# Graph attention kernel on 8 cores: one row block less shared with GpSimd in the third context, and one exponential moved behind the next features' high parts

## The chip, the cores and the metric

The kernel runs on the eight cores of one Trainium2 chip. Each core works on two graphs of 512 nodes and exchanges nothing with the others. The metric is the time of one execution on the device, in microseconds, of the slowest core. Before the change it is 268.84 us, the median of three runs (268.66 to 269.13).

## The reference, cut to what matters

There are sixteen graphs with a 512 x 384 matrix `x` and a 512 x 512 adjacency each. Two blocks follow one another, each added to its input:

```
h = relu(layernorm(x))
x = x + L0(h, adj)          # two layers of edge-scored attention
h = relu(layernorm(x))
x = x + L1(h, adj)          # one soft attention layer

# a layer of L0
u     = left scores above and on the diagonal, right scores below   (h W_left^T, h W_right^T against h, / sqrt(H))
e     = exp(u) * adj
ctx   = (e / (sum(e) + 1e-10)) @ (h W_lin^T + b_lin)
h     = relu(layer_norm(ctx) * ln_a + ln_b)
```

Scores, values and contexts are fp32 products. The kernel splits every fp32 operand into a high part (rounded to the form that TensorE takes fast) and a low part (the rest), and multiplies three times: high by high, high by low, low by high.

## The kernel before, in words

**Stages.** A core goes through six stages `s`. Stages 0 to 3 are the two edge-scored layers of its two graphs (graph `s % 2`), stages 4 and 5 the soft layer. A stage makes the features (transposes of `xhat` into PSUM banks "t", then `ht_hi` and `ht_lo`), the left and right mixed keys "ml" and "mr" (`mix`), the scores in four row blocks J, the weights `td` (mask, exponential, times the adjacency), their parts `d_hi` and `d_lo`, the values "hl" with parts `hl_hi` and `hl_lo`, and the context "c" of the stage in four row blocks b. Context q is computed one stage later: context 2 lies within stage 3, context 3 behind stage 3's scores and behind the first values of stage 4.

**Order of the work.** It is written out by hand: every engine has its own list of instructions and takes them strictly in that order, each behind the semaphore waits that stand in front of it. There is no scheduler. TensorE's list (`block.tensor`) is in stage 3: "ml", context 2, "mr", the scores of row blocks 0 and 1 (`edge_scores_first`), the values "hl" of stage 3, the scores of block 2, the transposes for stage 4, the scores of block 3. Then all of `ht_lo` of stage 4 is waited for, `values(4, "hl", 0)` runs (four row blocks, each opened by the bias product of line 791), then `context(3)`, `soft_scores(4)`, `values(4, "hr", 1)` and so on.

**Waits of TensorE that matter here.** `edge_scores(3, 3)` waits until row block 1 of stage 3 is masked (`masked`, by VectorE's `mask_of(3, 1)`). `values(4, "hl", 0)` waits for the three `ht_lo`. `context(3)` waits for `value_low(3, "hl", 3)`, that is for the last of the four `hl_lo` that GpSimd writes, then for a free bank, then for the low parts of the weights.

**ScalarE's list in stage 3** (line 628 on): the high parts of "ml", the split of a weight matrix, `context_rows(2)` (the context scaled by the row sum, into `xhat`), the high parts of "mr", `shared_norms(2)` (line 576), `exp_of(3, 0)`, `pre_norm(4)`, `exp_of(3, 1)` (line 537), three `feature_hi(4, k)` (line 506), `weight_hi_of(3, 0)` and `(3, 1)` (line 566), the four `values_hi(3, "hl")` (line 520), and then `exp_of(3, 2)` and `(3, 3)`.

**GpSimd's list in stage 3**: one weight split (line 391), `scale_and_shift(2, b)` for the shared blocks (lines 433 and 435), `weights_of(3, 0)` and `weights_of(3, 1)` (line 410: `td` times the adjacency, behind the exponential), `weights_lo(3, 0)` and `(3, 1)` (line 404), the four `values_lo(3, "hl")` (line 398), and then six operations of weight splits (line 391).

**VectorE's list in stage 3**: the low parts of "ml", `edge_rows(2)` (statistics of the context), the chain of `edge_scale()`, in which `centre(2, b)` (line 1162: subtract the mean, times the gain) and the low parts of "mr" (line 1305) are placed by hand between small steps; `residual(2)`, which finishes the norm (`affine`, line 1167), adds to `xres` (line 1173) and takes statistics, block by block, with `mask_of(3, 0)` inside; `pre_scale`, `pre_norm(4)` (line 1120), `mask_of(3, 1)` (lines 1350 to 1360), one value with bias (line 1331), `ht_lo` (line 1289), `mask_of(3, 2)`, `mask_of(3, 3)`, `weight_by_dve(3, 2)` and `(3, 3)` (line 1382), one low part of a value, the two `d_lo` of line 1387, three more low parts.

**Shared row blocks.** `SHARED[q]` names the row blocks of context q whose norm isn't done by VectorE alone: for them ScalarE applies mean and scale (`context_norm`) and GpSimd gain and bias (`scale_and_shift`); VectorE waits for `shifted` before it adds such a block to `xres`. For the other blocks VectorE does `centre` and `affine`.

Of the kernel before, what the change touches and what calls it, by code (L numbers as in the profile page):

```python
# [32 lines left out]
NB = S // P  # L33
# [64 lines left out]

SHARED = {2: [2, 3], 3: [3], 5: [0, 1]}


def shared_number(q, b):

    return [(s, c) for s in SHARED for c in SHARED[s]].index((q, b)) + 1


def gnn_kernel(nc, x_in, adj_in, adjt_in, w_in, vec_in, lnab_in, out):
    with ExitStack() as ctx:  # L110
# [138 lines left out]
        def count(s, k, per=NB):  # L249
            return s * per + k + 1  # L250

        def job(name, s, k=0):

            return JOBS[name, s, k] + 1

        def bank(name, s, k=0):
            return ring[JOBS[name, s, k] % 4]
# [15 lines left out]
        def w_number(s, slot):  # L273
            return 3 * (s // 2) + slot
# [5 lines left out]
        def weights_done(s, J):  # L280

            return count(s, J) - sum((s, J) > d for d in DVE_WEIGHTS)
# [89 lines left out]
        def _(pool):  # L372
# [15 lines left out]
            def split_w(n):  # L388
                pool.wait_ge(w_hi_done, w_splits(n))
                for k in range(NC):  # L390
                    pool.tensor_tensor(w_lo[:, n % 3, k, :], stage_of(n)[:, k, :], w_hi[:, n % 3, k, :].bitcast(F32),  # L391
                                       ALU.subtract).then_inc(w_lo_done, 1)
# [35 lines left out]
            def scale_and_shift(q, b):  # L428

                gain, bias = (V_LN_A, V_LN_B) if q < 4 else (V_GAMMA, V_BETA)  # L430
                block = rows_of[q][:, b, :]
                pool.wait_ge(normed_act, shared_number(q, b))
                pool.tensor_tensor(block, block, vec[:, gain, :], ALU.mult).then_inc(scaled, 1)
                pool.wait_ge(scaled, shared_number(q, b))
                pool.tensor_tensor(block, block, vec[:, bias, :], ALU.add).then_inc(shifted, 1)
# [9 lines left out]
            for s in range(4):  # L445
# [10 lines left out]
                if s == 3:  # L456
                    split_w(w_number(s + 1, 0))
                    for b in SHARED[2]:
                        scale_and_shift(2, b)
# [12 lines left out]
            mask_adj(0)  # L472
            for b in SHARED[3]:
                scale_and_shift(3, b)
# [17 lines left out]
        def _(act):  # L492
# [8 lines left out]
            def feature_hi(s, k):  # L501
                if s in (2, 3):
                    act.wait_ge(ht_pre, count(s - 2, k, NC))
                else:
                    act.wait_ge(ring_full, job("t", s, k))
                act.activation(ht_hi[s % 2][:, k, :], bank("t", s, k)[:, :], ACT.Relu).then_inc(ht_hi_done, 1)
# [27 lines left out]
            def exp_of(s, J):  # L534
                if s < 4:
                    act.wait_ge(masked, count(s, J))
                    act.activation(td[:, J, 0:S], td[:, J, 0:S], ACT.Exp).then_inc(exp_done, 1)  # L537
                else:
                    act.wait_ge(minus_ready, count(s - 4, J))
                    if (s, J) >= (4, 2):  # L540

                        act.wait_ge(turned, count(s - 4, J) - 2)
                    act.activation(exps[:, J % 2, :], score[J][:, :], ACT.Exp, scale=ROOT_H, bias=minus_mx[:, J:J + 1],
                                   accum_out=exp_total[:, J:J + 1]).then_inc(exp_done, 1)
# [12 lines left out]
            def weight_hi_of(s, J):  # L557
                if (s, J) in DVE_WEIGHTS:
                    act.wait_ge(weight_done_dve, DVE_WEIGHTS.index((s, J)) + 1)
                else:  # L560
                    act.wait_ge(weight_done, weights_done(s, J))
                if s == 5 or (s, J) == (4, 0):

                    act.wait_ge(ring_full, job("c", s - 1, NB - 1 if s == 4 else J))
                w = S if s < 4 else DW
                act.activation(d_hi[:, J, 0:w], td[:, J, 0:w], ACT.Copy).then_inc(weight_hi, 1)  # L566
# [12 lines left out]
            def shared_norms(q):  # L579

                act.wait_ge(context_scaled, q + 1)
                for b in SHARED[q]:
                    context_norm(q, b).then_inc(normed_act, 1)
# [36 lines left out]
            for s in range(4):  # L620
                x = s % 2
                if s > 0:
                    exp_of(s - 1, 2)
                    exp_of(s - 1, 3)
                    weight_hi_of(s - 1, 2)
                    weight_hi_of(s - 1, 3)
                mixed_hi_of(s, "ml")
                if s == 1:
                    split_w(w_number(s + 1, 0))
                if s == 3:  # L630
                    split_w(w_number(s + 1, 0))
                    context_rows(2)
                    mixed_hi_of(s, "mr")
                    shared_norms(2)
                    exp_of(s, 0)
                    pre_norm(4, xhat)
                    exp_of(s, 1)
                    for k in range(NC):
                        feature_hi(s + 1, k)
                    weight_hi_of(s, 0)  # L640
                    weight_hi_of(s, 1)
                    values_hi(s, "hl", hl_hi[x])
                    continue
                mixed_hi_of(s, "mr")
                if s == 1:
                    split_w(w_number(s + 1, 1))
                if s == 0:
                    pre_norm(1, xfirst1)
                else:
                    context_rows(s - 1)  # L650
                    act.wait_ge(context_scaled, s)
                    for b in range(NB):
                        context_norm(s - 1, b).then_inc(xhat_ready, 1)
                exp_of(s, 0)
                exp_of(s, 1)
                weight_hi_of(s, 0)
                weight_hi_of(s, 1)
                if s > 0:
                    values_hi(s, "hl", hl_hi[x])
                for k in range(NC):  # L660
                    feature_hi(s + 1, k)
                if s == 1:
                    split_w(w_number(s + 1, 2))
                if s == 2:
                    round_biases()
# [39 lines left out]

            for b in SHARED[5]:
                act.wait_ge(context_scaled, 4 + b + 1)
# [338 lines left out]
        def _(dve):  # L1046
# [129 lines left out]
            def residual(q):  # L1176

                normed, added = {}, {}
                own = [b for b in range(NB) if b not in SHARED[q]]
                last = None  # L1180
# [249 lines left out]
            for s in range(4):  # L1430
                if s > 0:
                    mask_of(s - 1, 2)
                    mask_of(s - 1, 3)
                    if s == 3:
                        weight_by_dve(2, 3)
                mixed_lo_of(s, "ml")
                if s == 3:
                    edge_rows(2)
                    scaling = edge_scale()
                    for b in range(NB // 2):  # L1440
                        next(scaling)
                        centre(2, b)
                    next(scaling)
                    mixed_lo_of(s, "mr", [0])
                    next(scaling)
                    next(scaling)
                    mixed_lo_of(s, "mr", [1])
                    finish(scaling)
                    for b, last in enumerate(residual(2)):
                        if b == 1:  # L1450
                            mixed_lo_of(s, "mr", [2])
                        if b == 3:
                            mask_of(s, 0)
                    scaling = pre_scale(last)
                    for b in range(3):
                        next(scaling)
                        values_bias(s, "hl", V_LIN + s // 2, [b])
                    finish(scaling)
                    pre_norm(4, xhat)
                    mask_of(s, 1)  # L1460
                    values_bias(s, "hl", V_LIN + s // 2, [NB - 1])
                    features(s + 1)
                    continue
                if s == 0:
                    mirror_adj(0)
                mixed_lo_of(s, "mr")
                if s == 1:
                    mirror_adj(1)
                if s == 0:

                    dve.wait_ge(vec_loaded[0], 32)
                else:
                    edge_rows(s - 1)
                    finish(edge_scale())
                mask_of(s, 0)
                mask_of(s, 1)
                if s > 0:
                    values_bias(s, "hl", V_LIN + s // 2)
                features(s + 1)
                if s == 2:  # L1480
                    biases_lo()
# [77 lines left out]
```

## Time and profile before

| | us |
|---|---|
| median of the runs | 268.84 (268.66 to 269.13) |
| the profiled execution, its time | 268.75 |
| its span on the slowest core (core 7) | 267.2 |
| spans of the eight cores | 266.1 to 267.2 |
| PE busy on core 7 | 248.7 (93%) |
| DVE, ACT, POOL busy | 169.8, 110.0, 122.2 |
| chain that ended last, by engine | PE 84%, DVE 5%, issue 4%, DMA 4%, ACT 1% |

PE is TensorE, DVE is VectorE, ACT is ScalarE and POOL is GpSimd. The span runs from the first to the last instruction of a core; the time of the execution is 1.55 us longer than the slowest span. All times of the trace are counted from the span's start. Two matmuls follow each other closer than one lasts, since they are pipelined: 0.17 to 0.18 us from start to start for 384 columns, where one is shown with 0.34 us. In a row "x3" means three instructions merged, the duration then runs from the start of the first to the end of the last, and the bracket tells how long the engine was idle before them and who released it.

### The profile page before, as it was taken

The numbers are of one execution on the slowest core, as the hardware profiler recorded it, in microseconds if no ns is written. First come the engines' busy times: TensorE is split into PE (matmuls) and PEld (weight loads), VectorE is DVE, ScalarE is ACT, GpSimd is POOL, SyncE is SP. The second block draws the span as 40 slices with busy tenths as digits, with TensorE's granted clock in tenths as the row PEclk, the third lists the DMA queues.
The fourth block names the chain that finished last, engine by engine and source line by source line (L and its number), as shares of the span: only waits on it lengthen the run. The fifth ranks groups of instructions, "written<-read, shape, count | busy, mean of one in ns | idle before, by whom it ended". The sixth has DMA issues, their size and how long they took to land.

```text
span 267.2 us, 4911 instructions; the slowest of 8 cores (266.1 to 267.2 us)
## 1 busy us (share of the span) xinstructions
PE 248.7 (93%) x1438; PEld 235.3 (88%) x1438; DVE 169.8 (64%) x508; ACT 110.0 (41%) x201; POOL 122.2 (46%) x136
## 2 busy tenths in 40 slices
PE   5899899999999999999999999999999999999910
PEld 5798699889999889999898998999998999999900
DVE  1648824345758233759447987838958667755895
ACT  2362315652276422374723218722545554324110
POOL 2198007744069800075630717994329544502460
PEclk9999999999999999999999999999999999999995
DMA  5998003924000300000030000000000000000302
GB/s 126 252 311 270 7 4 111 349 84 126 2 2 0 88 2 0 1 4 0 0 91 1 0 0 2 1 0 2 0 1 5 0 0 2 1 2 0 118 31 88
DMA packets 8697, 13.94 MB, mean 52 GB/s; under 512 B 736, under 2 KB 7136, under 8 KB 8672
## 3 DMA queue, kind: packets, MB, share of 16 engines
q1 hardware_dynamic: 8240, 13.05, 15.9%
q10 hardware_dynamic: 432, 0.59, 0.9%
q8 instruction: 12, 0.20, 0.3%
q14 instruction: 13, 0.11, 0.1%
HBM read 12.06 MB, written 1.57 MB: 51 GB/s over the span
## 4 chain that ended last, share of the span: by engine, by line
PE 84%; DVE 5%; issue 4%; DMA 4%; ACT 1%; DVEq 0%; SPq 0%; ACTq 0%
PE ring L717 15%; PE ring L719 15%; PE ring L718 15%; PE score L718 6%; PE score L719 6%; PE score L717 6%; PE ring L774 3%; PE ring L773 3%; PE ring L777 3%; PE ring L898 2%; DMA td<-in_w 2%; PE ring L791 2%; PE score L987 1%; DMA xres<-in_x 1%; DVE ht_lo L1289 1%
## 5 line engine op out<-in xcount | busy, mean ns | idle before, releaser
L410 POOL TENSOR_TENSOR td<-td,adjt 128x512 f32<-128x512 f32 x13 | 16.6, 1292 | 63.4 <-ACT td L537 63.4
L404 POOL TENSOR_TENSOR d_lo<-td,d_hi 128x512 fp32r<-128x512 f32 (+1 forms) x22 | 30.2, 1391 | 15.0 <-ACT d_hi L566 15.0
L719 PE MATMUL ring<-w_hi,ht_lo 128*128 128x384 f32 x96 | 32.4, 337 | 0.0
L717 PE MATMUL ring<-w_hi,ht_hi 128*128 128x384 f32 x96 | 32.3, 337 | 0.0
L718 PE MATMUL ring<-w_lo,ht_hi 128*128 128x384 f32 x96 | 32.2, 336 | 0.0
L717 PE MATMUL score<-mix,ht_hi 128*128 128x384 f32 (+1 forms) x96 | 29.9, 311 | 0.0
L719 PE MATMUL score<-mix,ht_lo 128*128 128x384 f32 (+1 forms) x96 | 29.6, 308 | 0.0
L718 PE MATMUL score<-mix,ht_hi 128*128 128x384 f32 (+1 forms) x96 | 29.6, 308 | 0.0
L1305 DVE TENSOR_TENSOR mix<-ring,mix 128x512 fp32r<-128x512 f32 x24 | 15.8, 686 | 21.0 <-ACT mix L513 20.8
L717 PE MATMUL ring<-hl_hi,d_hi 128*128 128x386 f32 x84 | 28.7, 341 | 0.0
L719 PE MATMUL ring<-hl_hi,d_lo 128*128 128x386 f32 x84 | 28.5, 340 | 0.0
L718 PE MATMUL ring<-hl_lo,d_hi 128*128 128x386 f32 x84 | 28.5, 339 | 0.0
L391 POOL TENSOR_TENSOR w_lo<-w_stage,w_hi 128x384 fp32r<-128x384 f32 x21 | 21.3, 1041 | 5.9 <-ACT w_hi L499 5.9
L566 ACT ACTIVATE d_hi<-td 128x512 fp32r<-128x512 f32 (+1 forms) x24 | 15.7, 667 | 17.0 <-POOL td L410 9.0
L513 ACT ACTIVATE mix<-ring 128x512 fp32r<-128x512 f32 x24 | 13.5, 599 | 21.5 <-PE ring L719 16.0
L572 ACT ACTIVATE xhat<-ring,small 128x384 f32<-128x384 f32 x16 | 9.3, 582 | 23.3 <-DVE small L1140 23.3
L717 PEld LDWEIGHTS score<-mix,ht_hi 128*128 128x128 f32 x96 | 18.1, 188 | 0.3
L718 PEld LDWEIGHTS score<-mix,ht_hi 128*128 128x128 f32 x96 | 18.0, 188 | 0.1
L719 PEld LDWEIGHTS ring<-w_hi,ht_lo 128*128 128x128 f32 x96 | 18.0, 188 | 0.0
L718 PEld LDWEIGHTS ring<-w_lo,ht_hi 128*128 128x128 f32 x96 | 18.0, 188 | 0.0
L717 PEld LDWEIGHTS ring<-w_hi,ht_hi 128*128 128x128 f32 x96 | 18.0, 188 | 0.0
L719 PEld LDWEIGHTS score<-mix,ht_lo 128*128 128x128 f32 x96 | 18.0, 188 | 0.0
(185 smaller groups left out, 630.6 us busy)
## 6 DMA issues: line engine op xcount, KB each, us to landing
w_stage<-in_w SPq DMA_DIRECT2D x7, 576.0 KB, 4.7
adjt<-in_adjt SPq DMA_DIRECT2D x2, 1024.0 KB, 8.2
xres<-in_x SPq DMA_DIRECT2D x6, 192.0 KB, 9.5
vec<-in_vec SPq DMA_DIRECT2D x1, 960.0 KB, 9.9
out<-xres SPq DMA_DIRECT2D x1, 768.0 KB, 3.6
out<-xres SPq DMA_DIRECT2D x4, 192.0 KB, 1.9
adjt<-in_w SPq DMA_DIRECT2D x1, 576.0 KB, 10.9
vec<-in_vec SPq DMA_DIRECT2D x1, 576.0 KB, 9.5
```

The costliest lines, as they stand in the source:

```text
L391: pool.tensor_tensor(w_lo[:, n % 3, k, :], stage_of(n)[:, k, :], w_hi[:, n % 3, k, :].bitcast(F32), ALU.subtract).then_inc(w_lo_done, 1)
L404: pool.tensor_tensor(d_lo[:, J, 0:w], td[:, J, 0:w], d_hi[:, J, 0:w].bitcast(F32), ALU.subtract).then_inc(weight_lo, 1)
L410: pool.tensor_tensor(td[:, J, 0:S], td[:, J, 0:S], adjt[s % 2][:, J, :], ALU.mult).then_inc(weight_done, 1)
L513: act.activation(hi[:, k, :], bank(name, s, k)[:, :], ACT.Copy).then_inc(mixed_hi, 1)
L566: act.activation(d_hi[:, J, 0:w], td[:, J, 0:w], ACT.Copy).then_inc(weight_hi, 1)
L572: act.activation(rows_of[q][:, b, :], bank("c", q, b)[:, 0:H], ACT.Copy, scale=rden[:, b:b + 1]).then_inc(context_read, 1)
L717: pe.matmul(dst, a[0], b[0], start=start, stop=False)
L718: pe.matmul(dst, a[0], b[1], start=False, stop=False)
L719: return pe.matmul(dst, a[1], b[0], start=False, stop=stop)
L773: pe.matmul(bank(name, s, c)[:, :], w[0], high, start=k == 0, stop=False)
L774: pe.matmul(bank(name, s, c)[:, :], w[1], high, start=False, stop=False)
L1305: dve.tensor_tensor(lo[:, k, :], bank(name, s, k)[:, :], hi[:, k, :].bitcast(F32), ALU.subtract).then_inc(mixed_lo, 1)
```

## The change

In context 2 row block 2 is no longer shared: VectorE centres it and applies gain and bias, and ScalarE and GpSimd have one block (3) instead of two. In ScalarE's list of stage 3 the exponential of row block 1 goes behind the three high parts of stage 4's features.

```diff
-SHARED = {2: [2, 3], 3: [3], 5: [0, 1]}
+SHARED = {2: [3], 3: [3], 5: [0, 1]}
...
                     shared_norms(2)
                     exp_of(s, 0)
                     pre_norm(4, xhat)
-                    exp_of(s, 1)
                     for k in range(NC):
                         feature_hi(s + 1, k)
+                    exp_of(s, 1)
                     weight_hi_of(s, 0)
                     weight_hi_of(s, 1)
                     values_hi(s, "hl", hl_hi[x])
...
                 if s == 3:
                     edge_rows(2)
                     scaling = edge_scale()
-                    for b in range(NB // 2):
+                    for b in range(NB - 1):
                         next(scaling)
                         centre(2, b)
                     next(scaling)
```

## Rows read from the trace of the kernel before

**Rows 1.** Waits of PE from 120 us on: total, times, longest
```profile
PE ring L791 <- DVE ht_lo L1289: 1.0, 3, 0.6
```
**Rows 2.** Chain that ended last, 156 to 176 us: start, us, what
```profile
161.15 0.59 ACT ht_hi L506
...
163.04 0.69 DVE ht_lo L1289
...
164.19 0.41 PE ring L791
```
**Rows 3.** Timeline of PE: start, us, line, operation; two stretches of core 7
```profile
159.26 1.47 PE L898 MATMUL ring<-ident,xhat 128*128 128x128 f32 x12
160.67 0.41 PE L717 MATMUL score<-mix,ht_hi 128*128 128x384 f32 x1
...
171.30 0.38 PE L717 MATMUL ring<-hl_hi,d_hi 128*128 128x386 f32 x1
```
**Rows 4.** Timeline of PE, the same place one stage earlier
```profile
117.45 1.47 PE L898 MATMUL ring<-ident,xhat 128*128 128x128 f32 x12
118.68 0.42 PE L717 MATMUL score<-mix,ht_hi 128*128 128x384 f32 x1
```
**Rows 5.** Timeline of ACT, 160 to 167 us
```profile
160.62 0.63 ACT L537 ACTIVATE td<-td 128x512 f32<-128x512 f32 x1 [1.33 <-DVE td L1360]
161.15 1.55 ACT L506 ACTIVATE ht_hi<-ring 128x512 fp32r<-128x512 f32 x3
162.58 1.16 ACT L566 ACTIVATE d_hi<-td 128x512 fp32r<-128x512 f32 x2
163.62 1.77 ACT L520 ACTIVATE hl_hi<-pt 128x384 fp32r<-128x384 f32 x4
165.28 1.15 ACT L537 ACTIVATE td<-td 128x512 f32<-128x512 f32 x2
```
**Rows 6.** Timelines of PE and ACT, stage 5's transposes and high parts
```profile
198.37 1.47 PE L898 MATMUL ring<-ident,xhat 128*128 128x128 f32 x12
```
```profile
200.00 1.58 ACT L506 ACTIVATE ht_hi<-ring 128x512 fp32r<-128x512 f32 x3 [0.88 <-PE ring L898]
```
**Rows 7.** Timeline of DVE, 127 to 172 us
```profile
127.76 1.02 DVE L1382 TENSOR_TENSOR td<-td,adjt 128x512 f32<-128x512 f32 x1 [0.83 <-ACT td L537]
...
141.94 0.61 DVE L1162 SCALAR_TENSOR_TENSOR xhat<-xhat,moments,vec 128x384 f32<-128x384 f32 x1
...
143.96 0.69 DVE L1305 TENSOR_TENSOR mix<-ring,mix 128x512 fp32r<-128x512 f32 x1 [0.39 <-ACT mix L513]
...
146.53 1.14 DVE L1167 SCALAR_TENSOR_TENSOR xhat<-xhat,small,vec 128x384 f32<-128x384 f32 x2
...
150.41 1.28 DVE L1173 SCALAR_TENSOR_TENSOR xres<-xhat,xres 128x384 f32<-128x384 f32 x1 [0.51 <-POOL xhat L435]
...
159.97 0.56 DVE L1360 SCALAR_TENSOR_TENSOR td<-score,adjn 128x384 f32<-128x384 f32 x1
...
166.02 2.69 DVE L1382 TENSOR_TENSOR td<-td,adjt 128x512 f32<-128x512 f32 x2 [0.58 <-ACT td L537]
...
169.12 2.29 DVE L1387 TENSOR_TENSOR d_lo<-td,d_hi 128x512 fp32r<-128x512 f32 x2
```
**Rows 8.** Timeline of POOL, 155 to 172 us
```profile
161.39 1.29 POOL L410 TENSOR_TENSOR td<-td,adjt 128x512 f32<-128x512 f32 x1 [6.14 <-ACT td L537]
163.37 2.53 POOL L404 TENSOR_TENSOR d_lo<-td,d_hi 128x512 fp32r<-128x512 f32 x2 [0.69 <-ACT d_hi L566]
165.85 5.01 POOL L398 TENSOR_TENSOR hl_lo<-pt,hl_hi 128x384 fp32r<-128x384 f32 x4
```
**Rows 9.** Timeline of POOL, the same four operations a stage earlier
```profile
120.06 3.68 POOL L398 TENSOR_TENSOR hl_lo<-pt,hl_hi 128x384 fp32r<-128x384 f32 x4
```
**Rows 10.** Timelines of POOL and PE on core 0, in front of context 3
```profile
165.24 5.00 POOL L398 TENSOR_TENSOR hl_lo<-pt,hl_hi 128x384 fp32r<-128x384 f32 x4
```
```profile
170.60 0.42 PE L717 MATMUL ring<-hl_hi,d_hi 128*128 128x386 f32 x1
```

## The prediction

> **What bounds the kernel now.** I read the page first: PE is busy for 93% of the span and makes up 84% of the chain that ended last, so a change counts only where it lengthens or shortens a hole in PE's stream. The second view is the list of PE's waits: from 120 us on there is a single line, three waits on `ht_lo` of 1.0 us in all, the longest 0.6 [rows 1]. That longest one lies in the stretch of the change. The chain shows its parts [rows 2]: ACT starts the first `ht_hi` of stage 4 at 161.15, DVE ends the last `ht_lo` at 163.04 + 0.69 = 163.73, and PE's values of stage 4 begin at 164.19. The third view is the timeline of each engine from 140 to 180 us, for what stands ahead of that wait, and for what is nearly late without showing as a wait. POOL is what is nearly late: its four `hl_lo` end at 165.85 + 5.01 = 170.86 [rows 8], and context 3, which needs the last of them, starts on PE at 171.30 [rows 3].
>
> **How nearly.** On core 0 POOL ends at 165.24 + 5.00 = 170.24 and PE starts context 3 at 170.60 [rows 10], 0.36 us later, and that first matmul is shown with 0.42 us where the stream's have 0.34, as the first one behind the wait of [rows 2] is (0.41). So 0.36 us is about what it takes from POOL's last write through the remaining semaphore waits to the matmul. Core 7 has 0.44, so its slack is 0.08 us. Context 3 is already bound by POOL within a tenth of a microsecond, though no view calls it a wait.
>
> **Part one, the sharing.** ACT loses one `context_norm` and POOL one `scale_and_shift`; both engines were idle soon after (POOL for 6.14 us ahead of 161.39 [rows 8]), so that alone gives nothing. DVE gains a `centre` of 0.61 us (141.94) and an `affine` of 1.14 / 2 = 0.57 us, and loses the wait of 0.51 us on POOL and the stretch of the add behind it, 1.28 against some 0.57 for a like operation, 0.71 us [rows 7]. The `centre` lies in the scale chain, where DVE stood idle for 0.39 us ahead of the second low part of "mr" [rows 7]; with the small step that moves ahead of that wait it adds next to nothing to the chain: I take 0, between -0.15 and +0.6. The first low part of "mr" comes 0.6 us later, and its cover is PE's left scores of block 1, which run first. Net on DVE: 0.57 - 0.51 - 0.71 = -0.65 us, and a few tenths more if its other operations are no longer stretched. So `mask_of(3, 1)`, which ends at 159.97 + 0.56 = 160.53 [rows 7], ends at about 159.8.
>
> What waited for that mask? PE's scores of block 3: they start 160.67 - 159.26 = 1.41 us behind the first transpose, and one stage earlier the same pair is 118.68 - 117.45 = 1.23 us apart [rows 3, 4]. So 0.18 us of hidden wait goes. It is not paid out, because PE then stands before `ht_lo` all the same, and `ht_lo` hangs on the transposes.
>
> **Part two, the moved exponential.** It is one ACT instruction and issues no DMA; it is moved past three ACT instructions and no queue but ACT's. In front of it, the first `ht_hi` starts at 161.15, behind the exponential of 160.62 [rows 5]. Without an exponential in the way, stage 5 has 200.00 - 198.37 = 1.63 us from the first transpose to the first `ht_hi` [rows 6]; here that gives 159.26 + 1.63 = 160.89, so the three `ht_hi`, the three `ht_lo` and the start of stage 4's values come 0.26 us earlier, at 163.93.
>
> Behind it everything is later. The next ACT instruction after the three `ht_hi` was at 162.58 [rows 5] and is now the exponential, at 162.58 - 0.26 = 162.32; it ends 0.63 us later at 162.95. POOL's `weights_of(3, 1)` started 161.39 - (160.62 + 0.63) = 0.14 us behind it [rows 5, 8] and now starts at 163.09. Behind that instruction POOL has, in order, two `weights_lo`, the four `hl_lo` and the weight splits. They are back to back now, as the idle 0.69 us before the `weights_lo` [rows 8] is used up: each of these costs 2.53 / 2 less the overlap, 1.24 us from start to start, so the `hl_lo` start at 163.09 + 3 x 1.24 = 166.81, against 165.85: **0.96 us later**. ACT's supply is in time: `d_hi` of block 0 at 162.85, of block 1 some 0.12 us behind the weight, at 164.5, the `hl_hi` from 165.04.
>
> **How long the four take.** Alone, a stage earlier, they took 3.68 us [rows 9]; here 5.01, because DVE runs operations with two SBUF inputs beside them, 2.69 us of line 1382 from 166.02 and those of line 1387 from 169.12 up to POOL's end at 170.86, 4.43 us of overlap [rows 7, 8]. That is 1.33 / 4.43 = 0.30 us lost per microsecond beside them. In the new order ACT gets to the exponentials of blocks 2 and 3 at 165.04 + 1.66 = 166.70 in place of 165.28 [rows 5], so DVE's line 1382 runs from 167.44 to 170.13 and line 1387 from about 170.53. With the end E of POOL's four: E - 166.81 = 3.68 + 0.30 x (2.69 + E - 170.53), so E = 171.6. The bounds are 3.68 us (no overlap counts), which ends at 170.5, and 5.01 us again, which ends at 171.8. I take 171.6, as the overlap starts 0.6 us later relative to POOL and is otherwise the same.
>
> **The Trainium skill on that overlap.** The rows show both sides stretched while they run at once: DVE's line 1382 took 1.02 us alone (127.76) and 2.69 for two beside POOL [rows 7]. The page "SBUF — State Buffer", section "SBUF: two separate sides", says of the port pair shared by DVE and GpSimd that it is an exclusive lock held for the whole instruction, so that one side blocks fully. This case's trace does not agree: a full lock would make the four take at least 3.68 + 3 x 1.02 = 6.7 us in the kernel before, and they took 5.01. What it would give here is rival C.
>
> **Sum.** PE could start context 3 at 171.30 - 0.26 = 171.04. POOL lets it start at 171.6 + 0.36 = 171.96. That is 0.66 us later than before, and the first matmul behind a real wait is held some 0.05 us longer, so +0.7 us. Of the other inputs DVE's `d_lo` of block 3 comes last: line 1387 ends at about 172.9, and context 3 wants it 9 x 0.18 = 1.6 us behind its start, at 173.6, so it is 0.7 us in time. Behind context 3 the stream of PE has no hole that could take the delay up: what follows on DVE, ACT and POOL hangs on context 3 itself, the two later waits of 0.2 us on `ht_lo` [rows 1] too. POOL's weight splits end about 0.8 us later, at 178; their cover is context 3 and the soft scores on PE. So the whole 0.7 us reaches the end. Against the profiled execution 268.75 + 0.7 = 269.45; that execution is 0.09 us under the median, so for a median I say **269.5 us**.
>
> **The rivals.**
> A. *POOL is in time after all* (not slower). The place is the four `hl_lo`; the price is 3.68 to about 4.0 us in place of 5.01, if their stretch comes from how the two engines happen to meet and not from the time they share. For it: four like operations did take 3.68 us when DVE was elsewhere [rows 9]. Against it: DVE's two pairs are still beside them by ACT's order. It decides from a POOL end of 171.04 - 0.36 = 170.68 downwards; then only the 0.26 us in front counts: 268.84 - 0.26 = 268.6 us.
> B. *DVE becomes the last one*: the exponentials of blocks 2 and 3 are 1.42 us later, and if `d_lo` of block 3 slips by over 0.7 us more, context 3 stops inside its first row block. For it: DVE passes from 0.9 us of rest to almost none. Against: I find the 0.7 us of margin. Price up to another 0.6 us: 270.1 us.
> C. *Full lock*: three DVE operations of 1.02 us each between the four of POOL's 0.92: 166.81 + 3.68 + 3.06 = 173.55, PE at 173.9, +2.6 us: 271.4 us. The trace speaks against it, as shown.
> D. *The sharing is what costs*: the added `centre` delays the low parts of "mr" and PE stalls in `edge_scores_first`. Some 0.3 us on top, 269.8; the idle 0.39 us of DVE speaks against.
>
> **Chances.** Forecast (+0.45 to +1.0 us, 269.3 to 269.85) 0.62; A 0.14; a partial form of it (POOL late by under 0.45 us, 268.8 to 269.3) 0.09; B 0.07; D 0.05; C 0.03. The measurement tells about 0.2% from no change, 0.54 us here: under 268.30 is faster, over 269.38 slower. A itself lies within 0.2%; only a gain that I don't see (a freer DVE shortening more than the wait) would be faster, 0.05 out of A. From the forecast some 0.10 falls below 269.38, so same is 0.09 + 0.09 + 0.10, about 0.28, and slower the rest, 0.67. The range of 268.8 to 270.2 leaves out A, C and the ends, under 2 in 10.
>
> **What would show it.** Right: in the new profile a PE wait on POOL's `hl_lo` of 0.7 to 1.0 us in front of context 3; POOL's `weights_of(3, 1)` at some 1.7 us later than before relative to the transposes, and no idle time on POOL between there and the weight splits; the first `ht_hi` 1.63 us behind the first transpose; the scores of block 3 1.23 us behind it; no wait of DVE on POOL in context 2. Wrong: context 3 straight behind the values (A), a hole within its first block released by DVE (B), or a hole before 156 us (D).

## The result, and the profile after

The changed kernel took 269.44 us (median of 20 runs) where the kernel before took 268.87 us (20 runs): a ratio of 1.002, 95% interval 1.0013 to 1.0027, that is 0.35 to 0.73 us more. One of the 20 (287.09 us) and a few executions of the experiments fell in a slow state, in which some cores take 15 us or more longer; the medians count them, the ratios leave them out. The profiled execution took 269.23 us; the spans of its cores are 266.8 to 267.7 us, on average 0.54 us over those of before. Core 5, the slowest, is shown.

The waits of PE (who waited for whom: total, times, longest):

```profile
PE ring L717 <- POOL hl_lo L398: 1.0, 1, 1.0
...
PE ring L791 <- DVE ht_lo L1289: 0.3, 1, 0.3
PE ring L791 <- issue: 0.3, 1, 0.3
```

The wait of 1.0 us on POOL is new. In front of stage 4's values PE now waits 0.31 us (the row at 163.63, put down to "issue") where the longest wait on `ht_lo` in [rows 1] was 0.6. The timeline of PE shows the same places as [rows 3]:

```profile
159.22 1.47 PE L898 MATMUL ring<-ident,xhat 128*128 128x128 f32 x12
160.45 0.42 PE L717 MATMUL score<-mix,ht_hi 128*128 128x384 f32 x1
...
163.63 0.41 PE L791 MATMUL ring<-bias_rows,minus_r 128*128 128x384 f32 x1 [0.31 <-issue]
...
171.92 0.42 PE L717 MATMUL ring<-hl_hi,d_hi 128*128 128x386 f32 x1 [1.03 <-POOL hl_lo L398]
```

All that follows is counted from the first of the twelve transposes (here 159.22), since cores and runs differ by up to a microsecond in absolute time, but by at most 0.14 us from there up to context 3. The scores of block 3 start at 1.23 us (1.41 in [rows 3]), the values of stage 4 at 4.41 (4.93 from [rows 2, 3]) and context 3 at 12.70 (12.04 in [rows 3]; 11.90 to 12.04 on the eight cores before, 12.69 to 12.71 after). So PE comes to the end of its values half a microsecond earlier and leaves there 0.7 us later. ACT and POOL (timelines, answering to [rows 5] and [rows 8]):

```profile
160.57 1.58 ACT L506 ACTIVATE ht_hi<-ring 128x512 fp32r<-128x512 f32 x3 [1.50 <-PE ring L898]
162.02 0.64 ACT L537 ACTIVATE td<-td 128x512 f32<-128x512 f32 x1
162.54 0.64 ACT L566 ACTIVATE d_hi<-td 128x512 fp32r<-128x512 f32 x1
164.18 0.63 ACT L566 ACTIVATE d_hi<-td 128x512 fp32r<-128x512 f32 x1 [1.00 <-POOL td L410]
164.72 1.75 ACT L520 ACTIVATE hl_hi<-pt 128x384 fp32r<-128x384 f32 x4
```
```profile
162.81 1.28 POOL L410 TENSOR_TENSOR td<-td,adjt 128x512 f32<-128x512 f32 x1 [7.76 <-ACT td L537]
164.05 2.56 POOL L404 TENSOR_TENSOR d_lo<-td,d_hi 128x512 fp32r<-128x512 f32 x2
166.57 5.00 POOL L398 TENSOR_TENSOR hl_lo<-pt,hl_hi 128x384 fp32r<-128x384 f32 x4
```

The exponential starts 2.80 us behind the transposes (1.36 before), POOL stands idle for 7.76 us in front of it, and then has no gap any more: its four `hl_lo` start at 7.35 us (6.59 before) and end at 12.35. Context 3 follows 0.35 us later. Behind context 3, the stretch up to stage 5's transposes is as long as before (27.1 us on all cores of both kernels).

The other half of the change, on DVE (timeline, answering to [rows 7]):

```profile
142.50 0.60 DVE L1162 SCALAR_TENSOR_TENSOR xhat<-xhat,moments,vec 128x384 f32<-128x384 f32 x1
...
144.06 0.69 DVE L1305 TENSOR_TENSOR mix<-ring,mix 128x512 fp32r<-128x512 f32 x1
...
148.50 0.77 DVE L1167 SCALAR_TENSOR_TENSOR xhat<-xhat,small,vec 128x384 f32<-128x384 f32 x1
149.19 1.37 DVE L1173 SCALAR_TENSOR_TENSOR xres<-xhat,xres 128x384 f32<-128x384 f32 x1
...
159.75 0.55 DVE L1360 SCALAR_TENSOR_TENSOR td<-score,adjn 128x384 f32<-128x384 f32 x1
```

The wait on POOL is gone and the idle 0.39 us in front of the second "mr" part too, but an add of 1.37 us stands in the row (the one of block 1): POOL's operation of line 435 runs from 148.99 to 150.14 beside it, and the stretch moved to another operation instead of going away. The mask of block 1 ends at 160.30, 1.08 us behind the transposes, where it was 1.27: earlier by 0.19 us.

### The profile page after: what moved, and what is told of

It is laid out like the page before. It is cut to its first block, busy times and chain, and to the rows that moved or that the text cites. A ratio compares the mean times of both kernels' runs of the same rounds, so it can differ in the third digit from the quotient of the medians.

```text
span 267.7 us, 4908 instructions; the slowest of 8 cores (266.8 to 267.7 us)
## 1 busy us (share of the span) xinstructions
PE 249.2 (93%) x1438; PEld 235.9 (88%) x1438; DVE 169.8 (63%) x510; ACT 109.6 (41%) x200; POOL 120.0 (45%) x134
## 4 chain that ended last, share of the span: by engine, by line
PE 80%; DVE 6%; issue 5%; POOL 3%; DMA 2%; ACT 2%; DVEq 0%; ACTq 0%; POOLq 0%
PE ring L717 14%; PE ring L719 14%; PE ring L718 14%; PE score L718 6%; PE score L719 6%; PE score L717 6%; PE ring L774 3%; PE ring L773 3%; PE ring L777 3%; PE ring L898 2%; DMA xres<-in_x 2%; POOL hl_lo L398 2%; PE score L987 1%; PE ring L791 1%; PE ring L823 1%
```

## The experiments

Each compares with the kernel before on the same chip. "Context 3", "values" and the like are counted from the first transpose of stage 3, as above.

**1. The sharing alone.** The exponential stays where it was.

```diff
-SHARED = {2: [2, 3], 3: [3], 5: [0, 1]}
+SHARED = {2: [3], 3: [3], 5: [0, 1]}
...
-                    for b in range(NB // 2):
+                    for b in range(NB - 1):
```

> Only the sharing is changed; the exponential of row block 1 stays in front of the three high parts. All places are counted from the first of the twelve transposes of stage 3. Theory (the move costs, the sharing gives a little): the mask of block 1 ends about 1.08 us behind the transposes as in the changed kernel (1.27 before), so the exponential starts at 1.18 and the first high part at 1.71 (1.89 before, 1.35 in the changed kernel); the values of stage 4 start at 4.75, POOL's four hl_lo at about 6.4 with 5.0 us, and context 3 at 11.8 to 11.9 (11.98 before, 12.70 after). Time 0.1 to 0.2 us under the kernel before. Rival (the sharing is what costs, through the added centre and affine on DVE): about 0.5 us over the kernel before, as the changed kernel.

Ratio 0.9983 (0.9974 to 0.9992), 268.33 against 268.74 us: faster. The first high part starts at 1.71 to 1.73 us, the values at 4.75, context 3 at 11.79 to 11.87, as expected. A second gain was not: in stage 5, line 817 starts 4.64 us behind that stage's first transpose on all cores, where the kernel before has 4.79. Together 0.3 us, within the interval. The rival falls: the sharing gives, it doesn't cost.

**2. The move alone.**

```diff
-                    exp_of(s, 1)
                     for k in range(NC):
                         feature_hi(s + 1, k)
+                    exp_of(s, 1)
```

> Only the exponential of row block 1 is moved behind the three high parts; two row blocks of context 2 stay shared. Theory: the order of ACT and POOL is that of the changed kernel, so POOL's weights of block 1 start about 3.6 us behind the first transpose, its four hl_lo at 7.35, context 3 at 12.7, with a PE wait of about 1.0 us on POOL; time 0.5 to 0.7 us over the kernel before, as the whole change. The scores of block 3 stay 1.35 to 1.41 us behind the first transpose. Rival (the sharing costs): no slower than the kernel before, and faster by up to 0.3 us since the high parts come earlier.

Ratio 1.0027 (1.0016 to 1.0038), 269.40 against 268.74 us: slower. Context 3 is at 12.69 to 12.73 us, POOL's four at 7.32 to 7.35, the PE wait on POOL 1.1 us. The whole loss is the move's. Note that the two halves don't add at context 3: the 0.15 us that the sharing gives there alone is gone in the changed kernel, since PE waits for POOL anyway.

**3. DVE takes one operation out of POOL's queue.** The changed kernel, with the low part of block 1's weights on DVE.

```diff
-DVE_SPLITS = [(3, 2), (3, 3)]
+DVE_SPLITS = [(3, 1), (3, 2), (3, 3)]
...
                 weights_lo(s, 0)
-                weights_lo(s, 1)
+                if s < 3:
+                    weights_lo(s, 1)
...
             mask_of(3, 3)
+            weights_lo_by_dve(3, 1)
             weight_by_dve(3, 2)
```

> The changed kernel, with the low part of the weights of stage 3's block 1 computed by DVE (behind its masks, where it sat idle for 2.2 us) in place of POOL. Theory (POOL's queue sets the start of context 3): POOL's four hl_lo start 1.24 us earlier, at 6.1 us behind the first transpose, and end at 11.1; context 3 is bound by PE's own values and starts at 11.5 to 11.6 (12.70 in the changed kernel, 11.98 before), with no PE wait on POOL. Time 1.1 us under the changed kernel and about 0.5 us under the kernel before. Rival (context 3 is late for DVE's low parts or something else than POOL's queue): PE stands at the same place or inside the first row block, and the time stays within 0.3 us of the changed kernel.

Ratio 0.9998 (0.9989 to 1.0007): no change, where 0.5 us less was expected. At context 3 it does what the theory says: POOL's four at 6.15, context 3 at 11.45 to 11.51 (12.70 in the changed kernel), no PE wait on POOL. That is 7.05 to 7.11 us behind the start of stage 4's values, as in the kernel before (4.88 to 11.93, core 0) and in experiment 1: PE's own pace. That POOL's queue set the start of context 3 in the changed kernel is shown. But of the half microsecond against the kernel before only 0.1 us arrives: from line 817 on to the end the cores need 64.5 to 64.65 us where the others need 63.95 to 64.2. PE has no hole there; the loss is in DVE's tail. DVE and POOL in this kernel (timelines, 254.8 us on):

```profile
255.13 0.16 DVE L1238 SCALAR_TENSOR_TENSOR small<-moments,small 128x1 f32<-128x1 f32 x1
255.60 1.19 DVE L1163 SCALAR_TENSOR_TENSOR adjt<-adjt,moments,vec 128x384 f32<-128x384 f32 x1 [0.30 <-DVE small L1238]
```
```profile
255.38 0.99 POOL L425 TENSOR_TENSOR xres<-adjt,xres 128x384 f32<-128x384 f32 x1 [0.76 <-ACT adjt L712]
```

And DVE and POOL in the kernel of experiment 1, at the same place:

```profile
255.45 0.16 DVE L1237 SCALAR_TENSOR_TENSOR small<-moments,small 128x1 f32<-128x1 f32 x1
255.57 0.62 DVE L1162 SCALAR_TENSOR_TENSOR adjt<-adjt,moments,vec 128x384 f32<-128x384 f32 x1
```
```profile
255.70 1.33 POOL L425 TENSOR_TENSOR xres<-adjt,xres 128x384 f32<-128x384 f32 x1 [0.76 <-ACT adjt L711]
```

There DVE goes from the small step to `centre` in 0.12 us and is 0.13 us ahead of POOL's addition; in experiment 3 it takes 0.47 us. That is late enough for POOL's addition (255.38 to 256.37) to be first, and DVE's `centre` ends 0.42 us behind it, after 1.19 us.

**4. DVE's products cut to 8 columns.** Leaves out the product with the adjacency for 504 of the 512 columns of stage 3's blocks 2 and 3.

```diff
-                dve.tensor_tensor(td[:, J, 0:S], td[:, J, 0:S], adjt[s % 2][:, J, :], ALU.mult).then_inc(weight_done_dve, 1)
+                w = S if s < 3 else 8
+                dve.tensor_tensor(td[:, J, 0:w], td[:, J, 0:w], adjt[s % 2][:, J, 0:w], ALU.mult).then_inc(weight_done_dve, 1)
```

> The changed kernel, with DVE's product of the exponentials with the adjacency of stage 3's blocks 2 and 3 done for 8 of 512 columns (so those weights are unmasked in the other columns). It measures what DVE's two-input operations cost POOL's four hl_lo. Theory of the prediction, 0.30 us lost per us of overlap: the overlap falls to DVE's two low parts, 2.3 us, so the four take 3.7 + 0.7 = 4.4 us in place of 5.0 and context 3 starts at about 12.1 us behind the first transpose. Rival (POOL's time follows from POOL alone, or only the last operations matter): 5.0 us again and 12.7. A full lock would give at least 3.7 + 2 x 1.0 = 5.7 us.

The profiled execution took 268.07 us. POOL's four take 4.12 to 4.16 us and context 3 starts at 11.82 to 11.84, lower than either number. The short operations themselves are what to look at (POOL and DVE, single instructions of core 2):

```profile
165.69 1.04 POOL L398 TENSOR_TENSOR hl_lo<-pt,hl_hi 128x384 fp32r<-128x384 f32 x1
166.24 0.51 DVE L1383 TENSOR_TENSOR td<-td,adjt 128x8 f32<-128x8 f32 x1 [2.21 <-ACT td L537]
166.66 0.90 POOL L398 TENSOR_TENSOR hl_lo<-pt,hl_hi 128x384 fp32r<-128x384 f32 x1
166.76 0.82 DVE L1383 TENSOR_TENSOR td<-td,adjt 128x8 f32<-128x8 f32 x1
```

A product of 8 columns takes 0.51 us, up to 166.75, and POOL's operation ends at 166.73; the next takes 0.82, up to 167.58, and POOL's ends at 167.56. Both wait for the whole of POOL's operation, and POOL's own stay as short as in [rows 9]. That is not sharing in proportion, the theory of the prediction.

**5. One more ACT instruction.** The changed kernel with a copy more at the start of ACT's list, to see why stage 5 had become shorter.

```diff
+            act.activation(pt[:, 3, P:2 * P], minus_r[:, :].bitcast(F32), ACT.Copy)
             act.activation(pt[:, 3, 0:P], minus_r[:, :].bitcast(F32), ACT.Copy)
```

> The changed kernel with one more short copy at the very start of ACT's list, which puts back the number of ACT instructions that the kernel before had in front of stage 5. In both kernels that have the new sharing the first high part of stage 5 starts 1.35 us behind the stage's first transpose, in both that have the old one 1.63 to 1.65, on all cores, though no instruction of stage 5 differs. Theory (it is where ACT's instruction stream is refilled, which the sharing moved by one instruction): 1.63 again, and the first line 817 of stage 5 at 4.80 in place of 4.64 us; time 0.15 us over the changed kernel, about 0.7 us over the kernel before. Rival (it is the work on DVE or POOL that the sharing changed): 1.35 and 4.64 stay, and so does the time, 0.55 us over the kernel before.

The first high part of stage 5 is back at 1.62 to 1.63 us on all cores (1.35 in the changed kernel), and line 817 starts at 4.92, even later than the 4.80 expected. The ratio is 1.0027 (1.0016 to 1.0038). So one ACT instruction more, with the work on DVE and POOL unchanged, makes the 0.28 us; that it is a refill of the instruction stream is only argued. ACT isn't alone in it: in experiments 6 and 7, with ACT's list as in the changed kernel and more instructions on DVE, the same high part starts at 1.43 to 1.44 (in 3 and 9, also with more on DVE, at 1.35 still).

**6. Experiment 3 with eight short memsets more on DVE.**

```diff
+            for q in range(8):
+                dve.memset(unread[:, q:q + 1], 0.0)
             dve.wait_ge(const_done, CONSTANTS)
```

> The kernel in which DVE takes the low part of block 1, with eight very short DVE memsets more at its start. Its PE stream was 0.5 us ahead of the kernel before at context 3 and still ahead at the end of PE's work, but the tail from PE's last instruction to the end was 13.3 us against 12.9, as DVE's centre of block 3 of the last context (255.60) came 0.35 us late and then met an addition of POOL: 1.19 us in place of 0.62. Theory (the late start is a refill of DVE's instruction stream, two instructions further on than before): with eight more it falls elsewhere, the centre takes 0.62 us again, the tail is 12.9 us, and the time 0.45 to 0.6 us under the kernel before. Rival (the tail is longer for what the new order does to the data or the banks): the tail stays at 13.3 us and the time within 0.2 us of the kernel before.

Ratio 0.9973 (0.9962 to 0.9984), 267.94 against 268.66 us, the fastest kernel of the study. Context 3 is at 11.44 to 11.52 as in experiment 3, DVE's `centre` of the tail starts in front of POOL's addition and takes 0.62 us, and from line 817 to the end the cores need 64.0 to 64.15 us. Stage 5's line 817 is early too, at 4.59 to 4.61 (4.79 before), which was not expected.

**7. DVE's products in halves.** The edit also halves the one product that DVE has in stage 2.

```diff
-                dve.tensor_tensor(td[:, J, 0:S], td[:, J, 0:S], adjt[s % 2][:, J, :], ALU.mult).then_inc(weight_done_dve, 1)
+                for lo in (0, S // 2):
+                    c = slice(lo, lo + S // 2)
+                    ins = dve.tensor_tensor(td[:, J, c], td[:, J, c], adjt[s % 2][:, J, c], ALU.mult)
+                ins.then_inc(weight_done_dve, 1)
```

> The changed kernel, with each of DVE's two products of stage 3 (line 1382, 512 columns) done in two instructions of 256. It asks how DVE and GpSimd share. Theory now (an operation of DVE with two SBUF inputs waits for GpSimd's operation to end, and GpSimd's next one for DVE's, so they alternate): the four pieces each wait for another of POOL's hl_lo, so the pair takes about 4 us in place of 2.3, POOL's four about 4.6 in place of 5.0, since each piece holds POOL for some 0.3 us, and DVE's low parts come some 2 us later, which opens a hole of PE inside the first row block of context 3. Rival (the theory of the prediction, both are slowed in proportion to the time they share): the pair takes 2.4 to 2.6 us, the four 5.0, and context 3 is where it was, 12.7 us behind the first transpose, with no hole behind it.

```profile
166.64 1.02 POOL L398 TENSOR_TENSOR hl_lo<-pt,hl_hi 128x384 fp32r<-128x384 f32 x1
167.17 0.77 DVE L1384 TENSOR_TENSOR td<-td,adjt 128x256 f32<-128x256 f32 x1 [2.21 <-ACT td L537]
167.61 1.05 POOL L398 TENSOR_TENSOR hl_lo<-pt,hl_hi 128x384 fp32r<-128x384 f32 x1
167.86 1.09 DVE L1384 TENSOR_TENSOR td<-td,adjt 128x256 f32<-128x256 f32 x1
168.63 1.20 POOL L398 TENSOR_TENSOR hl_lo<-pt,hl_hi 128x384 fp32r<-128x384 f32 x1
168.87 1.24 DVE L1384 TENSOR_TENSOR td<-td,adjt 128x256 f32<-128x256 f32 x1
169.78 1.05 POOL L398 TENSOR_TENSOR hl_lo<-pt,hl_hi 128x384 fp32r<-128x384 f32 x1
170.03 1.09 DVE L1384 TENSOR_TENSOR td<-td,adjt 128x256 f32<-128x256 f32 x1
```

The engines alternate (single instructions, core 5): the same product in four pieces takes 171.12 - 167.17 = 3.95 us where it took 2.32, each piece ending 0.28 us behind one of POOL's, while POOL's four take 4.2 us in place of 5.0. The hole came at another place than expected: 0.9 to 1.0 us of PE in front of context 3, for DVE's first `hl_lo` of stage 4, which frees its bank. The single execution took 270.38 us, 1.7 us over the kernel before; 1.0 to 1.2 of that lies behind stage 5's line 817 (65.05 to 65.25 us to the end), where on core 5 DVE meets POOL twice in the tail (0.91 us at 256.73 and 1.43 at 257.56), so this time is not the price of the halves alone. The prediction's proportional theory falls, the alternation stands.

**8 and 9. The controls for experiment 6**: the same eight memsets in the kernel before, and in the changed kernel.

> The kernel before with the same eight short DVE memsets at its start, and nothing else: the control for the kernel with the low part on DVE. Theory: what that kernel gained (0.7 us against the kernel before) comes for 0.5 us from context 3 starting earlier and for the rest from where the refills of DVE's stream fall; so the memsets alone move the time by at most 0.2 us either way, with context 3 at 11.9 to 12.05 us behind the first transpose as before. Rival (the eight instructions themselves are the gain): about 0.5 us or more under the kernel before.

> The changed kernel with the same eight memsets. Theory: POOL still sets context 3, at 12.7 us behind the first transpose with a PE wait of 1.0 us, so the time stays 0.4 to 0.7 us over the kernel before. Rival (the loss of the changed kernel was where its DVE stream is refilled): within 0.2 us of the kernel before.

The kernel before with the memsets: ratio 1.0024 (1.0014 to 1.0034), 0.65 us over (0.5 by the medians, 269.50 against 268.98), against both the theory's 0.2 us and the rival's gain. Context 3 (11.92 to 12.04) and stage 5 (4.79) are as before; the loss is in the tail, 64.6 to 64.75 us from line 817 on. The rows (DVE and POOL, core 7) are the collision of experiment 3 at a smaller operation, a single column:

```profile
256.06 0.21 DVE L1251 TENSOR_SCALAR small<-moments,small 128x1 f32<-128x1 f32 x1 [0.27 <-DVE moments L1102]
256.19 0.96 DVE L1237 SCALAR_TENSOR_TENSOR small<-moments,small 128x1 f32<-128x1 f32 x1
```
```profile
256.14 0.99 POOL L425 TENSOR_TENSOR xres<-adjt,xres 128x384 f32<-128x384 f32 x1 [0.76 <-ACT adjt L711]
```

The changed kernel with them: ratio 1.0012 (1.0004 to 1.0021), 0.3 us over the kernel before where 0.4 to 0.7 was expected; context 3 at 12.69 to 12.71 and the wait of 1.0 to 1.1 us on POOL are there, stage 5's line 817 is at 4.51 (4.64 in the changed kernel) and the stretch from there to the end at 64.0 to 64.1. So the memsets move stage 5 by 0 or 0.13 us and the tail by 0 or 0.6, depending on the kernel around them. Of experiment 6's 0.7 us, 0.5 is the order of work at context 3; the other 0.2 stands in stage 5 and is of this second kind.

## Why the prediction was right

**The mechanism of the loss held.** I said +0.7 us through POOL's queue at context 3, and all of it at the end, 269.5 us; measured are +0.73 us at context 3 on the average core (12.70 against 11.97), +0.57 us in the medians, and 269.44 us. Experiment 2 puts the whole loss on the moved exponential, experiment 3 shows that taking one operation out of POOL's queue brings context 3 back to PE's own pace, and experiment 1 that the sharing isn't what costs (rival D). Rivals A and B did not occur.

**But four of its terms were mis-sized, and two of them cancelled.**
- *The high parts come 0.26 us earlier* was too small. On core 7 of before they started at 1.89 us behind the transposes; now 1.35. My 1.63 came from stage 5 [rows 6], and experiment 5 shows that this place held a delay of 0.28 us of its own, which comes and goes with one instruction of ACT. So the exponential and POOL's four started 0.2 us earlier than I had them: at 7.35, where I had 166.81 - 159.26 = 7.55. `weights_of(3, 1)` came 1.46 us later than before (3.59 against 2.13) and not the 1.7 that I had named as a sign.
- *POOL's four take 4.79 us* (171.6 - 166.81) was too small: 5.00. The rate of 0.30 us per microsecond of overlap was a figure without a mechanism. With the alternation that experiments 4 and 7 show, single instructions can be read directly: first three of the four of [rows 9], alone, then those of the changed kernel (POOL and DVE, core 5):

```profile
121.05 0.88 POOL L398 TENSOR_TENSOR hl_lo<-pt,hl_hi 128x384 fp32r<-128x384 f32 x1
121.88 1.03 POOL L398 TENSOR_TENSOR hl_lo<-pt,hl_hi 128x384 fp32r<-128x384 f32 x1
122.86 0.88 POOL L398 TENSOR_TENSOR hl_lo<-pt,hl_hi 128x384 fp32r<-128x384 f32 x1
```
```profile
166.57 1.02 POOL L398 TENSOR_TENSOR hl_lo<-pt,hl_hi 128x384 fp32r<-128x384 f32 x1
167.09 1.04 DVE L1382 TENSOR_TENSOR td<-td,adjt 128x512 f32<-128x512 f32 x1 [2.21 <-ACT td L537]
167.54 1.32 POOL L398 TENSOR_TENSOR hl_lo<-pt,hl_hi 128x384 fp32r<-128x384 f32 x1
168.06 1.35 DVE L1382 TENSOR_TENSOR td<-td,adjt 128x512 f32<-128x512 f32 x1
168.82 1.47 POOL L398 TENSOR_TENSOR hl_lo<-pt,hl_hi 128x384 fp32r<-128x384 f32 x1
170.24 1.32 POOL L398 TENSOR_TENSOR hl_lo<-pt,hl_hi 128x384 fp32r<-128x384 f32 x1
```

  POOL's first ends at 167.59, DVE's product at 168.13, 0.54 us behind; POOL's second ends at 168.86, DVE's second product at 169.41, 0.55 behind; and so on. Three DVE operations fall between POOL's four. Alone the four take 1.04, 0.88, 1.03 and 0.88 us, here 1.02, 1.32, 1.47 and 1.32: each of the last three is 0.44 us longer, and 3.68 + 3 x 0.44 = 5.00. Behind the halves of experiment 7 it is 0.17 us, behind the 8 columns of experiment 4 0.02 us: what a DVE operation costs POOL goes with its own length, what it waits itself goes with POOL's. The two errors, 0.2 us each, cancel, so that the agreement of 12.70 with my 171.96 - 159.26 = 12.70 is luck in the second digit.
- *The mask ends 0.65 us earlier* was too large: 0.19. I took the 0.71 us of stretch at DVE's add to be lost with the wait; it was the wait for POOL's operation, and another add met it. It cost nothing here, as PE needed only 0.18 us.
- *The whole 0.7 us reaches the end* was too large, by 0.15 us. I looked for a hole of PE behind context 3 that could take up the delay, and found none; but stage 5 itself became shorter (4.64 in place of 4.79 us to line 817), which the sharing brought (experiment 1) and which one ACT instruction more takes back (experiment 5). So 0.73 us at context 3 became 0.54 to 0.57 us at the end.

**The view of the lock was wrong.** Against the Trainium skill, "SBUF — State Buffer", section "SBUF: two separate sides", I held that a full lock would take 6.7 us, and called the trace a refutation. The price was the fault: the 1.02 us that I read as "alone" [rows 7, 127.76] is itself a blocked one, as POOL's operation of line 410 (kernel before) ran from 126.94 to 128.24, and 128.24 + 0.54 = 128.78 is where DVE ends. A like operation, DVE's `d_lo` in experiment 7, with POOL idle since 170.83, takes 0.67 us:

```profile
126.94 1.30 POOL L410 TENSOR_TENSOR td<-td,adjt 128x512 f32<-128x512 f32 x1 [3.20 <-ACT td L537]
```
```profile
171.54 0.67 DVE L1390 TENSOR_TENSOR d_lo<-td,d_hi 128x512 fp32r<-128x512 f32 x1
```

Three DVE operations that each end 0.54 us behind POOL's put at most 3 x 0.54 = 1.62 us on 3.68, 5.3 us as an estimate; measured are 5.00, since 0.44 of each 0.54 reaches POOL. This case's traces agree with that rule of the Trainium skill: an 8-column product takes 0.5 and 0.8 us, a single column 0.96 us, each to the end of POOL's operation. Rival C's mechanism was what happens, in the kernel before already; only its price, and so its time, was wrong.

## What to carry to other kernels

When an instruction is moved in one engine's list, follow what it feeds: here it fed the engine whose queue was already within 0.1 us of setting PE's next start, though no view called that a wait; look for work that ends just ahead of its user. Where two engines block each other by whole instructions, take the price of one from a place where the other is idle, and count the alternations; cutting an operation into pieces then makes it slower (2.32 us became 3.95, though POOL's four fell from 5.0 to 4.2). And before a gain below 0.3% is put down to an edit, compare the stretches that the edit doesn't touch: one ACT instruction more or less shifted stage 5 by 0.15 to 0.28 us, and eight DVE memsets shifted the tail by 0.6 us.

## What the runs showed of the hardware

- A DVE operation with two SBUF inputs waits for the end of the GpSimd operation under way, whatever its size (128x1: 0.96 us; 128x8: 0.51 and 0.82 us; 128x512: up to 1.41 us in the kernel before, 0.67 alone), and GpSimd's next is longer by 0.44 us behind 512 columns of DVE's, 0.17 behind 256 and 0.02 behind 8. DVE operations with one input in PSUM were not stretched (the three `ht_lo` took 1.89 us in the kernel before, beside POOL's line 410, and 1.89 us after, for the most part without it).
- Who starts first decides: in the tail DVE's `centre` is ahead of POOL's addition by 0.13 us (experiment 1); with a pause of 0.3 us in DVE's list POOL is first, and that costs 0.5 to 0.6 us (experiments 3 and 8).
- Instructions added far ahead of a place in an engine's list can move it: stage 5's first high part by 0.28 us with one ACT instruction (experiment 5), the tail by 0.5 to 0.6 us with eight on DVE (longer in experiment 8, shorter in 6 than in 3). The traces show reads of instructions by DMA near both places, but which engine each is for isn't shown, so the cause stays open.
